# A decoder layer's feed-forward: three maxima over partitions by PE transpose and VectorE, and the first block of up rounded in four pieces

**Profiler page.** How to read it: one execution, slowest core, us unless ns; L and a number is a source line. 1 busy time by engine, 2 the same in 40 slices (tenths; PEclk the granted TensorE clock), 3 DMA queues, 4 the chain that set the end, 5 groups by cost and what they waited for, 6 DMA issues and landing times. The chain is left out here.

```text
span 3977.4 us, 87950 instructions
## 1 busy us (share of the span) xinstructions
PE 3618.0 (91%) x37584; PEld 2926.8 (74%) x37584; DVE 2674.2 (67%) x4569; ACT 1603.8 (40%) x1851; POOL 753.0 (19%) x598
## 2 busy tenths in 40 slices
PE   6999999999999699999996999999999961399999
PEld 5777777777777577777774888887888850288887
DVE  3777777777777538777776555555666659666666
ACT  3333333333332223333322333335888866533332
POOL 1333333333333101111110000001211110022221
PEclk9999999999999899999987999999999985699999
DMA  2111111111110302222213343335778869655552
GB/s 80 40 40 48 40 40 40 48 40 40 40 39 29 112 25 87 76 89 73 87 52 110 127 151 143 146 122 204 287 302 307 308 275 416 277 207 207 208 206 77
DMA packets 151863, 521.51 MB, mean 131 GB/s; under 512 B 22336, under 2 KB 22336, under 8 KB 123840
## 3 DMA queue, kind: packets, MB, share of 16 engines
q1 hardware_dynamic: 151488, 516.01, 35.1%
HBM read 312.53 MB, written 203.42 MB: 130 GB/s over the span
## 5 line engine op out<-in xcount | busy, mean ns | idle before, releaser
L1997 PE MATMUL dn_acc<-ffn_wd_hi,dn_o_hi 128*128 128x512 f32 x768 | 299.9, 390 | 53.3 <-DVE dn_o_lo L2026 53.3
L1368 PE MATMUL ga_acc<-ffn_xt_hi,ffn_wg_hi 128*128 128x512 f32 x768 | 308.8, 402 | 0.6 <-DVE ffn_wg_lo L1451 0.6
L1612 PE MATMUL up_acc<-ffn_xt_hi,ffn_wu_hi 128*128 128x512 f32 x768 | 300.3, 391 | 6.5 <-PEq L1265 6.5
L522 POOL TENSOR_SCALAR_AFFINE_SELECT a_p_t<-a_p_t 128x1024 f32<-128x1024 f32 x128 | 198.6, 1572 | 554.4 <-ACT a_p_t L448 554.4
L1368 PE MATMUL ga_acc<-ffn_xt_hi,ffn_wg_lo 128*128 128x512 f32 x768 | 302.6, 394 | 0.0
L1368 PE MATMUL ga_acc<-ffn_xt_lo,ffn_wg_hi 128*128 128x512 f32 x768 | 301.5, 393 | 0.0
L1612 PE MATMUL up_acc<-ffn_xt_lo,ffn_wu_hi 128*128 128x512 f32 x768 | 300.3, 391 | 0.0
L1612 PE MATMUL up_acc<-ffn_xt_hi,ffn_wu_lo 128*128 128x512 f32 x768 | 300.1, 391 | 0.0
L1997 PE MATMUL dn_acc<-ffn_wd_hi,dn_o_lo 128*128 128x512 f32 x768 | 299.5, 390 | 0.0
L1997 PE MATMUL dn_acc<-ffn_wd_lo,dn_o_hi 128*128 128x512 f32 x768 | 299.4, 390 | 0.0
L1473 DVE TENSOR_REDUCE ffn_gate_max<-ga_stage 128x1 f32<-128x512 f32 x192 | 131.5, 685 | 232.2 <-ACT ga_stage L1407 232.2
(11 more groups left out here) (266 smaller groups left out, 9404.9 us busy)
## 6 DMA issues: line engine op xcount, KB each, us to landing
gate<-ga_stage SPq DMA_DIRECT2D x48, 1024.0 KB, 3.9
up_g_in<-gate SPq DMA_DIRECT2D x48, 1024.0 KB, 8.2
up<-ffn_u_in SPq DMA_DIRECT2D x48, 1024.0 KB, 4.4
ffn_u_in<-up SPq DMA_DIRECT2D x42, 1024.0 KB, 19.5
ffn_u_in<-up SPq DMA_DIRECT2D x14, 3072.0 KB, 10.5
silu<-up_h_int SPq DMA_DIRECT2D x48, 512.0 KB, 2.9
ffn_h_in<-silu SPq DMA_DIRECT2D x16, 1536.0 KB, 6.6
silu_abs<-ffn_h_ring SPq DMA_DIRECT2D x36, 512.0 KB, 5.8
```

The source lines that it names most:

```text
L522: nc.gpsimd.affine_select(out=keys, in_=keys, compare_op=ALU.is_ge, fill=0.0, base=(1 - g) * S, pattern=[[0, HG * K], [1, S]], channel_mul ...
L1368: mm = nc.tensor.matmul(acc[:, n % 4, :], w[:, k, j * P:(j + 1) * P], x[:, k, :], start=(k == 0 and m == 0), stop=(k == K - 1 and m == 2))
L1612: mm = nc.tensor.matmul(acc[:, n % 8, :], w[:, k, j * P:(j + 1) * P], x[:, k, :], start=(k == 0 and m == 0), stop=(k == K - 1 and m == 2))
L1997: mm = nc.tensor.matmul(acc[:, n % 4, :], o[:, n % 2, j, :], w[:, j, :], start=(j == 0 and m == 0), stop=(j == J - 1 and m == 2))
```

**Old kernel.**

| what | value |
|---|---|
| median of the runs | 3982.48 us |
| profiled execution: its own time, its span | 3979.1 us, 3977.4 us |
| busy: PE, DVE (VectorE), ACT (ScalarE), POOL (GpSimd) | 91%, 67%, 40%, 19% |
| reduction in GpSimd, gate (L1418), start and duration | 2124.02 us, 0.38 us |
| reductions in GpSimd, up (L1679, L1681) | 2720.58 us, 0.37 us; 2728.95 us, 2.33 us |
| reduction in GpSimd, product_top (L1854) | 3264.62 us, 0.38 us |
| reduction in GpSimd, down (L2005) | 3436.15 us, 0.35 us |
| ScalarE's rounding of 1,536 elements in down (L1986), mean | 1,491 ns |
| PE's idle time ahead of down (L1997) | 53.3 us |

**Reference program.**

```python
def act_qdq(x):
    scale = jnp.maximum(jnp.max(jnp.abs(x)) / 32767.0, 1e-12)
    return jnp.clip(jnp.round(x / scale), -32768.0, 32767.0) * scale

x    = act_qdq(x)
up   = act_qdq(x @ lpbq_dequant(w_up).T)      # 512 -> 1536
gate = act_qdq(x @ lpbq_dequant(w_gate).T)
sig  = fixed_qdq_u16(jax.nn.sigmoid(gate))
gate = act_qdq(gate * sig)
o    = act_qdq(gate * up)
return o @ lpbq_dequant(w_down).T             # 1536 -> 512
```

**Modification.** In gate, product_top and down a PE transpose of the 128 partial maxima, spread over 128 columns, into PSUM and a VectorE reduction take the place of GpSimd's operation; in gate they also come ahead of the second weight tile. In down ScalarE rounds the first block of up in four pieces of 128 columns, and the products of that block wait for one piece each.

```diff
# gate_stage
+            pe.wait_ge(reduced, 1)
+            nc.tensor.transpose(acc[:, 3, 0:P], part[:, 0:1].broadcast_to([P, P]), ident[:, :]).then_inc(everywhere, 1)
             transposes(0, 0)
...
-        @block.gpsimd
-        def _(pool):
-            pool.wait_ge(reduced, 1)
-            nc.gpsimd.partition_all_reduce(total[:, :], part[:, :], P, RMAX).then_inc(everywhere, 1)
...
             nc.vector.tensor_reduce(part[:, :], x_top[:, :], AX, ALU.max).then_inc(reduced, 1)
             quantise(0)
+            dve.wait_ge(everywhere, 1)
+            nc.vector.tensor_reduce(xs[:, 0:1], acc[:, 3, 0:P], AX, ALU.max).then_inc(xs_done, 1)
+            dve.wait_ge(xs_done, 1)
+            nc.vector.tensor_scalar(xs[:, 1:2], xs[:, 0:1], 1.0 / QMAX, 1e-12, ALU.mult, ALU.max).then_inc(xs_done, 1)
+            dve.wait_ge(xs_done, 2)
+            nc.vector.reciprocal(xs[:, 2:3], xs[:, 1:2]).then_inc(xs_done, 1)
             quantise(1)
             low_w(0)
-            dve.wait_ge(everywhere, 1)
-            nc.vector.tensor_copy(xs[:, 0:1], total[:, :]).then_inc(xs_done, 1)
-            nc.vector.tensor_scalar(xs[:, 1:2], total[:, :], 1.0 / QMAX, 1e-12, ALU.mult, ALU.max).then_inc(xs_done, 1)
-            dve.wait_ge(xs_done, 2)
-            nc.vector.reciprocal(xs[:, 2:3], xs[:, 1:2]).then_inc(xs_done, 1)
             low(0)
# product_top_stage
+            pe.wait_ge(reduced, 1)
+            nc.tensor.transpose(spread_top[:, :], part[:, 0:1].broadcast_to([P, P]), ident[:, :]).then_inc(everywhere, 1)
...
-            pool.wait_ge(reduced, 1)
-            nc.gpsimd.partition_all_reduce(total[:, :], part[:, :], P, RMAX).then_inc(everywhere, 1)
...
             dve.wait_ge(everywhere, 1)
+            nc.vector.tensor_reduce(total[:, :], spread_top[:, :], AX, ALU.max).then_inc(top_found, 1)
+            dve.wait_ge(top_found, 1)
# down_stage: the same three edits with spread_top, and
             def load_u(b):
-                sp.wait_ge(s["u_rounded"], b - 1)
+                sp.wait_ge(s["u_rounded"], b + 2)
...
-            round_u(0)
+            def round_first(c):
+                cols = slice(c * P, (c + 1) * P)
+                nc.scalar.activation(u_int[:, 0, :, cols], u_in[0][:, :, cols], ACT.Copy, scale=ms[:, 3:4]).then_inc(s["u_rounded"], 1)
+
+            round_first(0)
+            round_first(1)
             for n in range(N):
...
                 nc.scalar.activation(o_hi[:, n % 2, :, :], p_int[:, n % 2, :, :], ACT.Copy).then_inc(s["hi_done"], 1)
+                if n < 2:
+                    round_first(n + 2)
...
-                if n % 4 == 0:
-                    dve.wait_ge(s["u_rounded"], b + 1)
+                if n < 4:
+                    dve.wait_ge(s["u_rounded"], n + 1)
+                elif n % 4 == 0:
+                    dve.wait_ge(s["u_rounded"], b + 4)
```

More of the change, by code:

```diff
@@ L1274, in gate_stage @@
         stage = sb("stage", [P, NG, 4, TB])
-        part, total = sb("part", [P, 1]), sb("total", [P, 1])
+        part = sb("part", [P, 1])
         w_in, w_int, w_deq = sb("w_in", [P, 2, D]), sb("w_int", [P, 2, D], I16), sb("w_deq", [P, 2, D])
@@ L1772, in product_top_stage @@
         part, total, us = sb("part", [P, 1]), sb("total", [P, 1]), sb("us", [P, 1])
+        spread_top = ctx.enter_context(nc.psum_tensor("pt_spread_top", [P, P], F32))
         w_in, w_int, w_deq = sb("w_in", [P, W, D]), sb("w_int", [P, 2, D], I16), sb("w_deq", [P, 2, D])
@@ L1780, in product_top_stage @@
         h_ready = sem("h_ready")
-        reduced, everywhere, us_done = sem("reduced"), sem("everywhere"), sem("us_done")
+        reduced, everywhere, top_found, us_done = sem("reduced"), sem("everywhere"), sem("top_found"), sem("us_done")
         w_loaded = [sem(f"w_loaded{r}") for r in range(w_down.shape[0])]
@@ L1910, in _, with down_stage @@
                     quantise(w)
-def down_stage(nc, h_in, u_in, up, silu, x2, out, wd_hi, wd_lo, ms, prod_top, NBLK):
+def down_stage(nc, ident, h_in, u_in, up, silu, x2, out, wd_hi, wd_lo, ms, prod_top, NBLK):
     J = HID // P
@@ L1931, in down_stage @@
         acc = ctx.enter_context(nc.psum_tensor("dn_acc", [P, 4, D], F32))
+        spread_top = ctx.enter_context(nc.psum_tensor("dn_spread_top", [P, P], F32))
         u_loaded = [sem(f"u_loaded{u}") for u in range(2)]
@@ L1934, in down_stage @@
         part, total = sb("part", [P, 1]), sb("total", [P, 1])
-        s = {n: sem(n) for n in "reduced everywhere ps_done half_set u_rounded rounded hi_done lo_done products added stats stats_seen aggr var_done powed normed".split()}
+        s = {n: sem(n) for n in "reduced everywhere top_found ps_done half_set u_rounded rounded hi_done lo_done products added stats stats_seen aggr var_done powed normed".split()}
         x_loaded = [sem(f"x_loaded{u}") for u in range(2)]
@@ L1991, in _ @@
         def _(pe):
+            pe.wait_ge(s["reduced"], 1)
+            nc.tensor.transpose(spread_top[:, :], part[:, 0:1].broadcast_to([P, P]), ident[:, :]).then_inc(s["everywhere"], 1)
             for n in range(N):
@@ L2003, in _ @@
             nc.gpsimd.memset(half[:, :], -0.5).then_inc(s["half_set"], 1)
-            pool.wait_ge(s["reduced"], 1)
-            nc.gpsimd.partition_all_reduce(total[:, :], part[:, :], P, RMAX).then_inc(s["everywhere"], 1)
             pool.wait_ge(s["half_set"], 1)
@@ L2048, in _ @@
             dve.wait_ge(s["everywhere"], 1)
+            nc.vector.tensor_reduce(total[:, :], spread_top[:, :], AX, ALU.max).then_inc(s["top_found"], 1)
+            dve.wait_ge(s["top_found"], 1)
             nc.vector.tensor_tensor(ms[:, 5:6], total[:, :], ms[:, 7:8], ALU.mult).then_inc(s["ps_done"], 1)
@@ L2096, in ffn_phase @@
         rings.close()
-        down_stage(nc, h_in, u_in, up, silu, x2, out, wd_hi, wd_lo, ms, prod_top, NBLK)
+        down_stage(nc, ident, h_in, u_in, up, silu, x2, out, wd_hi, wd_lo, ms, prod_top, NBLK)
 def identity_stage(nc, tiles):
```

**After the run.** Run time stayed within half a per cent, down by 0.18%.

Over 22 runs of each on the same chips, in turns, the changed kernel takes 3970.22 us (median; 3959.58 to 3981.74) and the kernel before 3977.87 us (3967.52 to 3982.82). The ratio is 0.9982, with a 95% interval of 0.9975 to 0.9989: 7.2 us faster, 4.4 to 9.9. The profiled execution took 3974.86 us, its span is 3973.2 us.

A forecast was written before the change was run, and what follows sets the result against it. The prediction took product_top to be bound by DMA and PE to be busy to the end in down. Gate 1.0 plus down 3.5 gave 4.5 us off 3982.5, so 3978.0 us, range 3972.5 to 3983.0.

The forecast's parts named there:

- Product_top, forecast at 0 to 1 us: In product_top, bound by DMA: the maximum comes some 8 us sooner, but engines meet the same last load; gain 0 to 1 us.
- the DMA share of 1.02: In product_top between 3265 and 3280 us: DMA engines already at 421 GB/s, so transfers have no gap to give back.
- Down, forecast at 3.5 us: In down: the product starts near 3437.8 us instead of 3441.34, and PE, busy to the end, moves with it: 3.5 us.
- the right terms: In down: a rounding quarter costs about 1.5 us, the scale comes half a microsecond later, PE is busy to the end.
- Up, forecast at no loss: In up: the first GpSimd reduction pays about 8.4 us set-up, ScalarE's next step starts 4.9 us later, PE does not starve: 0.
- Gate, forecast at 1.0 us: In gate: the scale is there before ScalarE wants it, the first move loses 1.08 us idle, PE follows: 1.0 us.

**Why the prediction missed, and where it held.**

The change made the kernel 7.2 us faster (4.4 to 9.9); 4.5 us were forecast. The measured gain has two main causes. In down the first block of up is rounded in four pieces, so PE starts sooner and the stage is about 3.3 us shorter. In gate PE's clock no longer falls back in the first block, which made the stage some 3.7 us shorter in three of four traces. By the mean stage lengths of the traces of all kernels (a kernel counts as old or new for each stage by what it has there; left out are, in product_top, the two kernels with lighter loads, in down the one whose set-up moved there, and in gate those that delay x or keep PE busy), gate gives 2.84, down 3.33, product_top 0.63, and up takes 0.58 back: 6.2 us together, inside the interval.

**Product_top, forecast at 0 to 1 us although a wait of 9.2 us for GpSimd's maximum went: held.** With the maximum taken by PE and VectorE, ScalarE starts 8.3 us sooner, and the stage is 0.3 us shorter. With this part of the change alone the kernel took 1.0001 of the time before (0.9990 to 1.0013; some 2 us of GpSimd's set-up that moved to down are in it), and with this part alone undone it kept its gain (0.9984). The cause is shown, not argued: with one of the two load streams cut to an eighth in both kernels, the changed one's stage is 8.6 us shorter than the old one's (154.9 against 163.5). At full load the DMA engines move 352 GB/s in the stage's first 9.5 us before the change and 416 to 421 GB/s from there until the last load, and ScalarE's wait for loads grows from 43.4 to 60.3 us. The forecast read the limit from the DMA share of 1.02 as well, and that alone would not have been enough: in the changed kernel with the lighter loads the share was 0.94 to 1.03 for the first 98 us, and the earlier start counted in full. The wait for loads, 6.3 us there, is what tells the two apart.

**Down, forecast at 3.5 us: held, at 3.3.** With the four pieces alone the first matmul comes at 6.8 us of the stage in place of 10.7 and the stage is 538.7 us long, where kernels with the single rounding, and nothing to set up in GpSimd there, have 541.6 to 542.4. The forecast had the right terms: a piece took 1.5 us, the scale came 0.4 us later than before, and PE was busy to the end.

**Up, forecast at no loss: held in its effect, wrong in its size.** GpSimd's set-up, the time that its reduction over partitions stands still between the arrival of its operand and its start, did move there from gate, but cost 5.7 us and not 8.4, ScalarE's next step was late by 2 us and not by 4.9, and PE waited 0.2 us in the stage. The Trainium skill, page "GPSIMD Engine Reference", section "2.1 Instruction dispatch", says that the first call of a freshly loaded kernel pays about 6 us that no instruction in the profile shows. The traces agree with that in up and down, at a DMA share of 0.14 to 0.26 (5.9 to 6.5 us); in product_top, with DMA at about 0.9, it was 8.8 to 9.9 us.

**Gate, forecast at 1.0 us: this is the step that failed.** The prediction said that PE follows the scale by the 1.08 us that ScalarE stood idle. The earlier start itself is that size: counted from the landing of the stage's input x, the first matmul comes at 11.9 us in place of 12.4 to 13.1 (11.2 where the second weight tile was loaded ahead of x). But the term was read from one wait, and the first block has a second limit, which the forecast left at nothing: gate gave 2.8 us by the mean of the traces and 3.6 to 3.8 where the clock held. In every trace with the old start of the stage and no other work put on PE, its clock falls back to half there twice; the tile of twelve matmuls that it hits takes 4.6 us in place of 3.0. Ahead of each fall PE waits 2.0 us for a weight tile from VectorE. A wait of that length is not enough by itself: where the new start was given a late x, the second wait of 2.0 us was followed by no fall. That the slow tile makes VectorE late for the next weight tile, so that the loop feeds itself, fits the order of the rows and was not tested by itself. After the change the clock rose some 2.5 us after the first product, the first waits were 1.2 to 1.7 us, and it stayed up. That the clock is worth the rest was shown with the old start: twenty transposes on PE ahead of the first product, whose result nobody uses, shortened gate to 600.6 us from 603.8 to 604.9, with the first product no earlier (18.8 us). The Trainium skill, page "TensorE: Matmul & The Clock Gate", section "HAM oscillation — how this bites in real kernels", tells of such a loop, where waits for transfers between groups of matmuls let the clock fall each round. The windows of this stage show the same pattern, at 0.66 and 1.00 in turn, with waits of 2.0 us for VectorE in place of transfers.

**The level.** The predicted 3978.0 us stood on a median of three runs, 3982.48; over 22 runs the kernel before has 3977.87. Of the 7.8 us between 3978.0 and the measured 3970.2, 4.6 are that level, and of the other 3.2 gate gave 1.8 beyond its microsecond by the mean of the traces; what is left lies within the interval of the gain. A range of 3972.5 to 3983.0 had room for either of the two and not for both, though single executions of the kernel before range over 15 us. Why the first three executions lay so high no run shows, and their level is the larger part of the miss in microseconds.

What stays open: why the clock holds with the early start and not with a first product 0.5 us later. Of the nine traces without work put on PE ahead of it, the three with the first product at 18.0 to 18.2 us of the stage had the clock up, and the six with it at 18.4 to 19.6 us, four with the old start and two with the new one, had it falling. That is an order and not a cause, and it leaves open how often the clock holds in executions that were not traced: with the changed start of gate alone the kernel took 0.9997 of the time before (0.9985 to 1.0009).

**What to carry to other kernels.**

Before a removed wait is counted as a gain, look at what the engines of the stage wait for later on: where they wait for loads (43.4 us here) while DMA is at its ceiling, engines that begin sooner only wait longer for the same last byte, and moving fewer bytes is what shortened this stage (180.4 to 163.5 us). A DMA share near one without such waits does not mean that the earlier start is lost. Where a block at the start of a stage feeds PE in short groups, read the granted clock in windows of a few microseconds: here work that only kept PE busy ahead of the first product was worth about 3.8 us, with the first product no earlier. An operation that needs code set up in GpSimd is priced by its place among GpSimd's other work, so that taking one out moves the price to the next.

**What the hardware showed beyond the forecast.**

GpSimd's set-up ahead of a reduction over partitions, counted from the configuring instruction to the reduction's start, took 5.9 us with DMA at a share of 0.14 (down, with product_top alone changed), 6.3 to 6.5 us in up at 0.23 to 0.26, 7.3 to 8.9 us in gate at 0.62 to 0.75, and 8.8 to 9.9 us in product_top at about 0.9. From stage to stage it is longer where DMA is busier. Within gate it does not follow the share (7.3 us at 0.75, 8.9 at 0.62), so that the load on DMA is the cause is not shown. A maximum over 128 partitions by a PE transpose and a VectorE reduction took 0.9 us from the partial maxima to the result (3254.51 to 3255.37), with PE at its low clock.
